# V's scratch with padded rows: four reads of a step in place of eight

**Trace summary.** The page is one execution under the profiler, slowest core; times in us unless marked ns, Lnnn a source line. Parts: engine busy times, 40 slices in busy tenths (PEclk is TensorE's granted clock), DMA queues, the critical chain, the costliest instruction groups (busy, mean ns, idle before and its releaser), DMA issues. The chain is left out here.

```text
span 1188.7 us, 54421 instructions; the slowest of 8 cores (1170.9 to 1188.7 us)
## 1 busy us (share of the span) xinstructions
PE 1045.4 (88%) x21790; PEld 886.7 (75%) x21790; DVE 960.4 (81%) x2891; ACT 880.8 (74%) x1726; POOL 882.1 (74%) x1163
## 2 busy tenths in 40 slices
PE   8978999899798898998899888899888899988985
PEld 7766877787687787777787777777777787777774
DVE  6977889889788888888888877988887888987742
ACT  4867788877687877777878777888677778777831
POOL 4858778877777877877877776877786877886742
PEclk9988999999999999999999999999999999999999
DMA  4467777677767777777777777776777777766763
GB/s 93 122 165 188 183 182 206 182 200 188 188 173 209 193 187 191 191 193 186 193 197 187 195 179 193 185 192 186 195 183 191 193 193 192 202 176 183 188 171 103
DMA packets 278510, 216.97 MB, mean 183 GB/s; under 512 B 107506, under 2 KB 242162, under 8 KB 278260
## 3 DMA queue, kind: packets, MB, share of 16 engines
q1 hardware_dynamic: 278260, 213.50, 69.3%
HBM read 93.07 MB, written 82.58 MB: 148 GB/s over the span
## 5 line engine op out<-in xcount | busy, mean ns | idle before, releaser
L775 PE MATMUL ps<-turned,vd 128*32 128x72 f32 x8192 | 202.4, 239 | 106.1 <-DMA turned<-flat 103.8
L775 PEld LDWEIGHTS ps<-turned,vd 128*32 128x32 f32 x8192 | 163.9, 148 | 133.4 <-DMA turned<-flat 117.0
L366 POOL TENSOR_TENSOR wgt<-prob,total 128x144 f32<-128x144 f32 x512 | 254.4, 528 | 3.2 <-DVE total L619 3.2
L454 ACT ACTIVATE kmask<-ps 32x360 f32<-32x360 f32 x512 | 236.3, 462 | 15.9 <-PE ps L712 11.5
L609 DVE TENSOR_TENSOR prob<-score,top 128x288 f32<-128x288 f32 x256 | 184.8, 762 | 4.4
L376 POOL TENSOR_TENSOR hid_sq<-hid 128x324 f32<-128x324 f32 x64 | 50.3, 786 | 182.7 <-ACT hid L484 182.7
L340 POOL TENSOR_TENSOR gn_rstd<-gn_var,minus_half 128x4 f32<-128x4 f32 x128 | 129.6, 1012 | 65.8 <-DVE gn_var L586 57.8
L712 PE MATMUL ps<-xn,wqk_s 128*128 128x360 f32 x512 | 176.6, 467 | 0.0
L761 PE MATMUL ps<-cst,wgt 128*128 128x128 f32 x1024 | 172.6, 292 | 0.5 <-ACT flat L467 0.5
L433 ACT ACTIVATE qbd<-ps,cst 128x480 f32<-128x480 f32 x256 | 159.0, 676 | 3.3
L380 POOL TENSOR_TENSOR ln_rstd<-ln_var,minus_half 108x12 f32<-108x12 f32 x64 | 145.3, 2270 | 20.9 <-DVE ln_var L638 20.8
(11 more groups left out here) (52 smaller groups left out, 1822.9 us busy)
## 6 DMA issues: line engine op xcount, KB each, us to landing
turned<-flat SPq DMA_DIRECT2D x512, 72.0 KB, 3.3
o_scr<-att SPq DMA_DIRECT2D x128, 288.0 KB, 4.4
canvas<-o_scr SPq DMA_DIRECT2D x64, 576.0 KB, 5.4
vd<-v_scr SPq DMA_DIRECT2D x512, 64.0 KB, 2.7
v_scr<-vnat SPq DMA_DIRECT2D x64, 360.0 KB, 3.9
xin<-in_x SPq DMA_DIRECT2D x192, 108.0 KB
out_y<-xres SPq DMA_DIRECT2D x64, 324.0 KB
cst<-in_consts SPq DMA_DIRECT2D x1, 131.0 KB, 3.6
```

The costliest lines, as they stand in the source:

```text
L366: ins = nc.gpsimd.tensor_tensor(view(wgt[j], 0, P, w * PAIRS * P + hh * KEYS + 2 * w, (BLOCK, 16), (5, 3), (1, 3)), view(prob[j], 0, P, hh ...
L454: ins = nc.scalar.activation(kmask[j][n * 32:n * 32 + 32, n * QCOLS:(n + 1) * QCOLS], ps[n * 32:n * 32 + 32, KB:KB + QCOLS], ACT.Copy)
L775: ins = nc.tensor.matmul(view(ps, 64 * e + 32 * hp, 32, OB + a * 4 * NT, (16 * NT, 2), (1, 4 * NT)), view(vd[s % VRING], 0, P, at, (VREST, ...
```

**Timings so far.**

| engine | busy us | share of the span |
|---|---|---|
| TensorE matmul | 1045.4 | 88% |
| TensorE weight load | 886.7 | 75% |
| VectorE | 960.4 | 81% |
| GpSimd | 882.1 | 74% |
| ScalarE | 880.8 | 74% |
| DMA, queue of all issued transfers | | 69.3% of 16 engines |

**Task.**

```python
qkv = jnp.einsum('bhwc,oc->bhwo', x, w_qkv)                  # x: group norm of the input, (8192, 9, 9, 64)
win = qkv[:, ri[:, None, :, None], ri[None, :, None, :], :]  # 4 x 4 windows of 3 x 3 pixels, stride 2
q, k, v = jnp.split(win.reshape(b, 16, 9, 192), 3, axis=-1)  # then split into 4 heads of 16
attn = jnp.einsum('bhwid,bhwjd->bhwij', q, k) * 16 ** (-0.5) + bias
attn = jax.nn.softmax(attn, axis=-1)
out = jnp.einsum('bhwij,bhwjd->bhwid', attn, v)
# out is added onto a 9 x 9 canvas, then w1, layer norm, gelu, w2, and x + the result
```

**Patch.** A row of the scratch now belongs to one pixel and one pair of heads, and is as wide as both pairs: the other pair's half holds zeros, written once at the start by six transfers. The store of V becomes two transfers, one for each pair of heads, in runs of 1 KB. A read fills a block of 32 partitions with four rows of 2 KB on each, zeros included: four reads of 256 KB in place of eight of 64 KB. The rows of a block now alternate between the pairs of heads, so the softmax weights are written by GpSimd at every second element. Two of three clearings of vd by VectorE go.

```diff
--- before.py
+++ after.py
@@ -54,7 +54,7 @@
     out_v = out.rearrange("(s m k) r c f -> s m (k r c) f", m=4, k=PAIRS).rearrange("s m (p n) f -> s p m (n f)", n=XPARTS)
 
 
-    v_scr = [nc.dram_tensor(f"v_scr{q}", [2 * GP + 1, VPX], fp32, kind="Internal") for q in range(2)]
+    v_scr = [nc.dram_tensor(f"v_scr{q}", [2 * GP + 1, 2 * VPX], fp32, kind="Internal") for q in range(2)]
     o_scr = [nc.dram_tensor(f"o_scr{q}", [2, NT * C, NWIN], fp32, kind="Internal") for q in range(2)]
 
     ctx = ExitStack()
@@ -191,6 +191,7 @@
 
         neighbour = [n ^ 1 for n in range(32)]
         NWEIGHTS = 10
+        NPAD = 6
         NSETUP = 3
 
         def landed(s, n=1, ring=2):
@@ -235,26 +236,22 @@
                 q = s % 2
 
                 if s >= 2:
-                    sp.wait_ge(v_in[(s - 2) % VRING], landed(s - 2, 2 * BLOCKS, VRING))
+                    sp.wait_ge(v_in[(s - 2) % VRING], landed(s - 2, BLOCKS, VRING))
+                if s == 0:
+                    sp.wait_ge(v_pad, 16 * NPAD)
                 sp.wait_ge(v_copied[1], s + 1)
-                sp.dma_start(bass.AP(v_scr[q], 0, [[VPX, GP], [GP * VPX, 2], [1, VPX]]),
-                             view(vnat[q], 0, GP, 0, (VPX, 2), (1, VPX))).then_inc(v_put[q], 16)
+                for hh in range(2):
+                    sp.dma_start(bass.AP(v_scr[q], hh * (VPX + VRUN), [[2 * VPX, GP], [2 * GP * VPX, 2], [1, VRUN]]),
+                                 view(vnat[q], 0, GP, hh * VRUN, (VPX, 2), (1, VRUN))).then_inc(v_put[q], 16)
 
             def get_v(s):
                 q = s % 2
 
                 after(sp, av_done[3], s - VRING + 1)
-                sp.wait_ge(v_put[q], landed(s))
-                if s == 0:
-                    sp.wait_ge(v_pad, 32)
-                    sp.wait_ge(v_zero, VRING)
-                for kk in range(2):
-                    for g in range(2):
-                        for hh in range(2):
-                            src = bass.AP(v_scr[q], (kk * GP + g * (GP // 2)) * VPX + hh * VRUN,
-                                          [[VPX, KEYS], [10 * VPX, 4], [1, VRUN]])
-                            sp.dma_start(view(vd[s % VRING], (kk * 2 + g) * BLOCK + hh * KEYS, KEYS, hh * VRUN,
-                                              (VPX, 4), (1, VRUN)), src).then_inc(v_in[s % VRING], 16)
+                sp.wait_ge(v_put[q], landed(s, 2))
+                for n in range(BLOCKS):
+                    src = bass.AP(v_scr[q], n * GP * VPX, [[VPX, BLOCK], [20 * VPX, 4], [1, VPX]])
+                    sp.dma_start(view(vd[s % VRING], n * BLOCK, BLOCK, 0, (VPX, 4), (1, VPX)), src).then_inc(v_in[s % VRING], 16)
 
             def place_w(s, j):
 
@@ -315,7 +312,10 @@
 
             sp.wait_ge(v_zero, 1)
             for q in range(2):
-                sp.dma_start(bass.AP(v_scr[q], 2 * GP * VPX, [[VPX, 1], [1, VPX]]), vd[0][0:1, 0:VPX]).then_inc(v_pad, 16)
+                for kk in range(2):
+                    sp.dma_start(bass.AP(v_scr[q], kk * 2 * GP * VPX, [[2 * VPX, GP], [1, 2 * VPX]]),
+                                 vd[0][0:GP, 0:2 * VPX]).then_inc(v_pad, 16)
+                sp.dma_start(bass.AP(v_scr[q], 4 * GP * VPX, [[2 * VPX, 1], [1, 2 * VPX]]), vd[0][0:1, 0:2 * VPX]).then_inc(v_pad, 16)
             whole(iteration)
 
             for slot in range(RING):
@@ -364,7 +364,7 @@
                 for w in range(2):
                     for hh in range(2):
                         ins = nc.gpsimd.tensor_tensor(
-                            view(wgt[j], 0, P, w * PAIRS * P + hh * KEYS + 2 * w, (BLOCK, 16), (5, 3), (1, 3)),
+                            view(wgt[j], 0, P, w * PAIRS * P + hh + 4 * w, (BLOCK, 16), (10, 3), (2, 3)),
                             view(prob[j], 0, P, hh * 18 + w * NT, (36, 16), (3, 3), (1, 3)),
                             view(total[j], 0, P, hh * 2 + w, (4, 16), (0, 3), (0, 3)), ALU.mult)
                 ins.then_inc(weighted[j], 1)
@@ -440,7 +440,7 @@
                 act.wait_ge(v_done[j], s + 1)
                 if j == 0:
 
-                    after(act, v_put[q], landed(s - 2))
+                    after(act, v_put[q], landed(s - 2, 2))
                 nc.scalar.activation(view(vnat[q], 0, GP, j * VREST // 2, (VREST, 4 * HD), (1, VREST // 2)),
                                      view(ps, 0, GP, VK, (VREST // 2, 4 * HD), (1, VREST // 2)), ACT.Copy).then_inc(v_copied[j], 1)
 
@@ -540,8 +540,7 @@
 
         @block.vector
         def _(dve):
-            for q in range(VRING):
-                nc.vector.memset(vd[q][:, :], 0.0).then_inc(v_zero, 1)
+            nc.vector.memset(vd[0][:, :], 0.0).then_inc(v_zero, 1)
 
             nc.vector.memset(ps[:, SC:SC + SCOLS], 0.0).then_inc(scores_zero, 1)
             for j in range(2):
@@ -764,7 +763,7 @@
             def attend(s, r):
 
                 pe.wait_ge(w_placed[r // 2], landed(s, BLOCKS, 1))
-                pe.wait_ge(v_in[s % VRING], landed(s, 2 * BLOCKS, VRING))
+                pe.wait_ge(v_in[s % VRING], landed(s, BLOCKS, VRING))
 
                 after(pe, av_copied[(r - 1) % 4], s if r == 0 else s + 1)
                 for a in range(4):
```

**Predicted.** SyncE's queue was taken to bound the step, TensorE close behind and bounding after the change. Saving 40 us of TensorE's 103.8 us weights wait, less 2 us for clearing the scratch, gave 1152 us, range 1105 to 1205 us.

**After the run.** The kernel now needs 1.4% more time.

The changed kernel took 1212.13 us, the median of four runs (1205.14 to 1216.93), against 1192.47 us for the kernel before on the same chip (1188.57 to 1206.29): a ratio of 1.0145, with a 95% interval of 1.0096 to 1.0194. The ratio is an estimate from the fast runs and not the quotient of the two medians, which is 1.0165 and lies in the interval. The change is small, under 2%, and clear of the noise: the kernel is slower. The profiled execution took 1216.05 us, and the span of its slowest core is 1214.3 us.

What follows compares the result with a forecast made beforehand.

Steps and rivals of the forecast that it cites:

- That SyncE's queue bounds the step: SyncE's queue issues with gaps of about 0.1 us, so it is full and bounds the 16.5 us step, TensorE close behind.
- its wait for the canvas, which was to stay: TensorE's wait for the canvas, 20.0 us over the run, was forecast to remain after the change.
- The step of 16.5 us: Length of one mid-run pipeline step, read from V's reads starting at 611.94 us and again at 628.37 us.
- That the doubled bytes take back only part of the gain: V's reads double from 512 to 1024 KB a step, adding about 2 us of transfer time to 12.2 us.
- engines some 0.9 busy: At a step near 16 us, the transfer engines were forecast some 0.9 busy, with transfers landing later.
- 40 us of TensorE's wait for the softmax weights going away: Of TensorE's 103.8 us wait for the reordered weights that SyncE's queue sends late, 40 us was counted as saved.
- That a second store adds one issue of 0.5 us: On SyncE's queue a V store takes 0.46 us, so two stores should hold it for some 1.0 us a step.
- the 2.5 us of relief: With four larger reads and two stores, a step needs about 2.5 us less of SyncE's queue, 14 us.
- That an issue is not long for its size: On SyncE's queue, size does not lengthen an issue: the canvas read, nine times larger, takes 0.37 us.
- The strongest way to the other side: Transfer engines hold V's read issues as long as before; the extra store adds 0.5 us per step; slower by over 0.5%: 0.20.
- the 3.0 us that the forecast counted on: Four larger V reads should hold SyncE's queue for some 3.0 us a step, where eight took 5.81 to 6.39 us.

**Why the prediction was wrong.**

The prediction was 1152 us, faster; the kernel took 1212.13 us, 1.45% slower. The main cause is the doubled bytes of V's reads. With the four reads cut to the bytes of before and the rest of the change kept, the kernel took 1151.37 us, 0.962 of the kernel before; so the bytes cost 5.2% of its time, more than the whole loss. The second cause is the split store, without which the changed kernel would not have lost: 1192.03 us, 0.9961.

- **That SyncE's queue bounds the step: right.** Four reads in place of eight, with bytes and store as before and the rest of the change in place, took 1148.25 us, a ratio of 0.9589. That is about the size of gain that was forecast for the whole change. TensorE's mean wait for the softmax weights fell from 88.9 to 8.8 us there; its wait for the canvas, which was to stay, rose from 25.7 to 75.2 us and took more than half of that back. The step of 16.5 us, read from one turn, was a short one: the mean from 250 to 1000 us is 17.6 us over the eight cores, 16.0 us of it issuing. The Trainium skill, in "DMA: Bandwidth & Descriptors", section "Issuing engines are not separate DMA queues", says that the time to initiate a transfer is usually small relative to the transfer. The trace agrees for a single one, as an issue of the weights has a median of 0.575 us and takes 3.3 us to land. But some 24 issues fill a step, and four fewer were worth 4.1%.
- **That the doubled bytes take back only part of the gain: this step failed, by size.** The prediction put them at 2 us of transfer time a step; the change as a whole added 3.1 us (12.9 to 16.0 us, means over the eight cores), and 3.0 us of that went when the reads were halved again (13.0 us). It foresaw engines some 0.9 busy (the share from 300 to 900 us came out at 0.89, from 0.74), and still counted on 40 us of TensorE's wait for the softmax weights going away. The wait went up instead, from a mean of 88.9 to 97.0 us over the eight cores. With the store in one piece it fell, but only to 66.3 us, and the kernel gained 0.4%: the bytes alone had taken back 3.7 of 4.1%. The weights are moved in two halves of four transfers, and the first half is issued right behind V's reads and the canvas read. It now goes out 1.9 us sooner, and its transfer ends 2.2 us later after its last issue (5.76 us for 3.55 us). From its data being ready to its landing it takes 10.7 us for 10.1 us before, 7.9 us with half reads, 10.1 us with full reads and one store. The kernel before with only its reads doubled in width took 1262.82 us, a ratio of 1.0561, and TensorE waited 137.3 us for the weights on average (ready to landed 11.2 us).
- **That a second store adds one issue of 0.5 us: this step failed too, by size.** The store was taken as 0.46 us twice; the two hold the queue for 2.65 us a step on the slowest core, against 0.62 us before. Of the 2.2 us that the reads gave up in the queue, the store took 2.0 us, so the 2.5 us of relief that the prediction counted on came to 0.2 us. The price of 0.46 us was read where the transfer engines had a share of 0.74. With one store and the full reads the kernel took 1192.03 us (0.9961), so the split costs 1.8%; alone on the kernel before it cost 1.6% (1215.98 us). Most of it is the second issue: two stores of longer runs and no more packets gave 1206.4 us (1.0078).
- **That an issue is not long for its size: right for a transfer's own bytes, wrong as a general price.** The canvas read, 576 KB, still takes 0.34 us of the queue, and eight reads of V of double width held it no longer than before (5.55 for 5.75 us a step). But an issue was longer where other transfers kept the engines busier: the same single store had a median of 324 ns beside half reads and of 1265 ns beside full ones.
- **The strongest way to the other side, 1222 us, was near in time by luck and off in mechanism.** It had the reads hold the queue as long as before. They hold it for 3.55 us instead of 5.75 us, near the 3.0 us that the forecast counted on; the queue's time went to the store, and the bytes showed in the landings.

In ratios, along the way from the kernel before to the changed one: four fewer reads to 0.9589; the doubled bytes from there to 0.9961; the second store from there to 1.0145. The steps aren't independent: where the bytes are those of before and the reads four, the second store costs 0.3%, and on the kernel before 1.6%.

A part of the loss is not waiting. The same number of matmuls, 21790, was busy for 1061.9 us on the slowest core after the change and for 1045.4 us before it, while the granted clock was lower: the median over the cores of a die was 0.969 and 0.968 of full speed before, 0.957 and 0.963 after, and 0.988 and 0.990 with half reads and two stores. The clock record has only two levels, full and half (2.4 and 1.2 GHz), and the time at half speed goes with the waits for the weights: 76 us per core on average before, 96 us after, 27 us with half reads and two stores, 143 us with eight double reads. The waits for the weights were 88.9, 97.0, 12.4 and 137.3 us per core in the same four kernels. The Trainium skill's "TensorE: Matmul & The Clock Gate", section "HAM oscillation — how this bites in real kernels", describes waits for DMA that leave the clock lowered for the matmuls behind them; the four kernels agree in order, though no run here held the waits fixed and changed the clock alone.

The runs that changed the bytes also changed the values: half reads give TensorE more zeros to multiply, double reads fewer. The order holds without that, too. In four kernels in which V has as many zeros (the one before, the same with two stores, the changed one, and that with one store) waits of 88.9, 112.6, 97.0 and 66.3 us go with 76, 99, 96 and 65 us at half speed. What the zeros alone would do to the time is not shown.

Left open: whether the transfer engines themselves were full, the memory behind them or the path between. The share of busy time doesn't tell these apart, and no run tried it.

**What to carry to other kernels.**

Four reads in place of eight helped this kernel, whose issuing queue had almost no pauses, as long as the bytes stayed (0.9589); the zeros added to merge them took back 3.7 of the 4.1% in the landings. Here the transfer engines were busy for a share of only 0.74 on average, but the transfers that end a wait were issued right behind the ones that grew. Before merging, price the added bytes at the landing of the transfer that the critical engine waits for, and leave the step's other transfers, the store here, in one piece.

**What the runs showed that I had not expected.**

The time that an issue holds the queue is no constant of the instruction. The store of V, 360 KB in one transfer, took a median of 324 ns with the transfer engines at a share of 0.77 and of 1265 ns in the kernel with full reads, whose engines were at 0.90; the minimum was 323 ns in both. The bytes of other transfers are enough for this: in the kernel before, the median was 456 ns, and with nothing but its reads doubled in width it was 1250 ns, at a share of 0.94. And a short issue still costs when the queue has almost no pauses: a second store with a median of 456 ns per issue added 18.9 us to the kernel before (1215.98 us against 1197.04 us), 0.3 us in each of 64 steps.
